# Paired query and key tails, sums of squares on ScalarE, and the first norm's statistics and rows moved within a turn

### What does this kernel compute?

```python
def _L0_attn_ref(x, W_qkv, b_qkv, W_proj, b_proj):
    qkv = x @ W_qkv + b_qkv
    q, k, v = jnp.split(qkv, 3, axis=-1)
    q = q.reshape(b, HEADS, n, HIDDEN)      # k and v alike
    energy = jnp.einsum('bhqd,bhkd->bhqk', q, k)
    attn = jax.nn.softmax(energy, axis=-1) / scaling
    out = jnp.einsum('bhal,bhlv->bhav', attn, v)
    return out.reshape(b, n, HEADS * HIDDEN) @ W_proj + b_proj

def _L0_ffn_ref(x, gate_w, w13, w2, norm_w):
    probs = jax.nn.softmax(xf @ gate_w.T, axis=-1)
    top_p, top_i = jax.lax.top_k(probs, TOP_K)
    # each pick gets the next slot of its expert, up to cap
    buf = jnp.zeros((E * cap + 1, Dx), x.dtype).at[safe].set(x_rep)
    z = 2.0 * buf
    z = z * jax.lax.rsqrt(jnp.mean(z * z, axis=-1, keepdims=True) + EPS) * norm_w
    g, u = jnp.split(z @ w13, 2, axis=-1)
    y = buf + silu(g) * u @ w2              # gathered back, weighted by top_p

h = _L0_tok_ref(x, W, b, cls_tok, pos_emb); h = concatenate([h, txt])
h = h + _L0_attn_ref(_layernorm(h), ...)
h = h + _L0_ffn_ref(_layernorm(h), ...)
```

### What was edited?

The last 64 of the 192 channels of the queries and keys (tails) of two neighbouring ring banks are copied together: two copies of 64 x 330 on each of ScalarE and VectorE for a pair of banks, in place of four of 64 x 165. For that the weight columns are put in another order, and both banks are freed after the second. The sums of squares for the RMS norm go from VectorE to ScalarE. The statistics of the first norm go from step 8 to behind the second query chunk, and GpSimd forms its rows behind the scatter. Picks are chosen earlier, counting comes before the first query chunk, and the seventh value product goes between queries and keys. 28 instead of 26 passes of the second projection come before the next scores.

```diff
--- before.py
+++ after.py
@@ -77,14 +77,13 @@
                 uses += routing[0:1] if s == 5 and follows else []
                 uses += routing[1:2] if s == 6 and follows else []
                 uses += y[0:1] if s == 9 else []
-                uses += [v[s - 4]] if s >= 4 and leads else []
-            uses += q[0:1] if leads else []
-            uses += routing[2:] if follows else []
-            uses += q[1:] + k + v[7:] if leads else []
-            return uses + y[1:]
+                uses += [v[s - 4]] if 4 <= s < 10 and leads else []
+            if not leads:
+                return uses + routing[2:] + y[1:]
+            return uses + (routing[2:] if follows else []) + q + v[6:7] + k + v[7:] + y[1:]
 
         self.lists = {
-            "before": xt + v[:4] + q + k + v[4:],
+            "before": xt + v[:4] + q + v[4:5] + k + v[5:],
             "first": turn(False, True),
             "mid": turn(True, True),
             "last": turn(True, False),
@@ -158,8 +157,9 @@
         def sem(name):
             return persistent.enter_context(nc.semaphore(name))
 
-        bank = [persistent.enter_context(nc.psum_tensor(f"bank{n}", [128, 512], F32)) for n in range(8)]
-        ring = bank[:GB]
+        ring_banks = persistent.enter_context(nc.psum_tensor("ring_banks", [128, GB, 512], F32))
+        ring = [ring_banks[:, n, :] for n in range(GB)]
+        bank = ring + [persistent.enter_context(nc.psum_tensor(f"bank{n}", [128, 512], F32)) for n in range(GB, 8)]
         score_bank = bank[5:7]
         probs_t_bank = bank[7]
 
...
@@ -450,6 +454,14 @@
             if part == "after":
                 begin += uses.size("last")
             return ring[(begin + uses.lists[part].index(name)) % GB]
+
+        def tail_banks(part, kind, n):
+
+
+            begin = {"before": 0, "first": uses.size("before")}.get(part, uses.size("before") + uses.size("first"))
+            first = (begin + uses.lists[part].index((kind, n - 1))) % GB
+            assert first + 1 < GB
+            return ring_banks[:, first:first + 2, 2 * SP:2 * SP + S].rearrange("p k s -> p s k")
 
         def carried(eng, row, carrier):
 
...
@@ -747,7 +761,7 @@
 
             def rms_scale(b):
 
-                wait(z_squares, b + 1)
+                wait(z_squares, b * 2 + 2)
                 ss, v, y, t, u = (rms[:, k, :] for k in range(5))
                 step(nc.gpsimd.tensor_scalar(v, ss, 4.0 / D, RMS_EPS, ALU.mult, ALU.add))
                 step(nc.gpsimd.tensor_tensor(y, v, minus_half[0:T0, 0:2], ALU.pow))
@@ -823,14 +837,14 @@
                 normed(7, i)
                 if follows:
                     rms_scale(i - 1)
+                if follows:
+                    rank(i - 1)
+                    scatter(i - 1)
                 if two_follow:
                     ln1_start(i + 2)
                     step(rs_polish(0), carry=True)
                     for t in range(2):
                         ln1_apply(t)
-                if follows:
-                    rank(i - 1)
-                    scatter(i - 1)
                 return step.n
 
             pads = [q_h[:, :, ROWS:], q_l[:, ROWS:], q_l1[:], o_l1[:], k_h[:, ROWS:], k_l[:, ROWS:], k_hl[:, ROWS:],
...
@@ -955,13 +969,17 @@
 
             def qk_high(i, part, kind, n):
                 src = use(part, i, (kind, n))
-                src = src[:, 0:3 * SP].rearrange("p (k s) -> p k s", k=3)
+                src = src[:, 0:2 * SP].rearrange("p (k s) -> p s k", k=2)
                 main, pair = (q_h[:, 0, :], q_h[:, 1, :]) if kind == "q" else (k_h, k_hl)
-                r = pair[:, 0:ROWS].rearrange("p (s j) -> p j s", j=HEADS)
-                pairs = main[:, 0:ROWS].rearrange("p (s j) -> p s j", j=HEADS)
-                nc.scalar.copy(pairs[:, :, 2 * n:2 * n + 2], src[:, 0:2, 0:S].rearrange("p k s -> p s k"))
-                nc.scalar.copy(r[0:64, 2 * n, :], src[0:64, 2, 0:S])
-                nc.scalar.copy(r[0:64, 2 * n + 1, :], src[64:128, 2, 0:S]).then_inc(ring_act, 1)
+                by_token = lambda t: t[:, 0:ROWS].rearrange("p (s j) -> p s j", j=HEADS)
+                last = nc.scalar.copy(by_token(main)[:, :, 2 * n:2 * n + 2], src[:, 0:S, :])
+                if n % 2:
+                    a.wait_ge(main_low, (0 if part == "before" else i * 4 + 4) + 2 * (kind == "k") + n // 2 + 1)
+                    ends = tail_banks(part, kind, n)
+                    for half in range(2):
+                        js = slice(2 * (n - 1) + 2 * half, 2 * (n - 1) + 2 * half + 2)
+                        last = nc.scalar.copy(by_token(pair)[0:64, :, js], ends[64 * half:64 * half + 64])
+                last.then_inc(ring_act, 1)
 
             def xt_high(i, part, b):
                 src = use(part, i, ("xt", 0))[:, 0:2 * S].rearrange("p (k s) -> p k s", k=2)
...
@@ -982,6 +1000,12 @@
                 src = use(part, i, ("zt", 0))[:, 0:2 * S].rearrange("p (k s) -> p k s", k=2)
                 nc.scalar.copy(z_t[:, 0, :], src[:, 0])
                 nc.scalar.copy(z_t[0:D1, 1, :], src[0:D1, 1]).then_inc(ring_act, 1)
+
+            def squares(b):
+                a.wait_ge(z_ready, b + 1)
+                for t in range(2):
+                    nc.scalar.activation(square[:, t, :], z_row[:, t, 0:D], ACT.Square,
+                                         accum_out=rms[:, 0, t:t + 1]).then_inc(z_squares, 1)
 
             def route_exps(b):
                 a.wait_ge(route_sub, b + 1)
@@ -1040,12 +1064,15 @@
                         o_high(i, part, s - 3)
                     if s == 5 and follows:
                         zt_evac(part, i, i - 1)
-                    if s >= 4 and leads:
+                        squares(i - 1)
+                    if 4 <= s < 10 and leads:
                         v_evac(i, part, i + 1, s - 4)
                 if leads:
-                    for kind in "qk":
-                        for n in range(4):
-                            qk_high(i, part, kind, n)
+                    for n in range(4):
+                        qk_high(i, part, "q", n)
+                    v_evac(i, part, i + 1, 6)
+                    for n in range(4):
+                        qk_high(i, part, "k", n)
                     v_evac(i, part, i + 1, 7)
 
             a.wait_ge(pads_ready, 2)
...
@@ -1224,18 +1254,20 @@
 
             def qk_low(i, part, kind, n):
                 src = use(part, i, (kind, n))
-                src = src[:, 0:3 * SP].rearrange("p (k s) -> p k s", k=3)
+                src = src[:, 0:2 * SP].rearrange("p (k s) -> p s k", k=2)
                 hm, lm, pair = (q_h[:, 0, :], q_l, q_h[:, 1, :]) if kind == "q" else (k_h, k_l, k_hl)
-                by_chunk = lambda t: t[:, 0:ROWS].rearrange("p (s j) -> p j s", j=HEADS)
+                by_token = lambda t: t[:, 0:ROWS].rearrange("p (s j) -> p s j", j=HEADS)
                 js = slice(2 * n, 2 * n + 2)
-                by_token = lambda t: t[:, 0:ROWS].rearrange("p (s j) -> p s j", j=HEADS)[:, :, js]
-                nc.vector.tensor_tensor(by_token(lm), src[:, 0:2, 0:S].rearrange("p k s -> p s k"), by_token(hm).bitcast(F32), ALU.subtract)
-                r = by_chunk(pair)
-                for k in range(2):
-                    j = 2 * n + k
-                    dst = by_chunk(q_l1)[0:64, j, :] if kind == "q" else r[64:128, j, :]
-                    last = nc.vector.tensor_tensor(dst, src[64 * k:64 * k + 64, 2, 0:S], r[0:64, j, :].bitcast(F32), ALU.subtract)
-                last.then_inc(ring_dve, 1)
+                last = nc.vector.tensor_tensor(by_token(lm)[:, :, js], src[:, 0:S, :], by_token(hm)[:, :, js].bitcast(F32), ALU.subtract)
+                if n % 2 == 0:
+                    last.then_inc(main_low, 1)
+                else:
+                    ends = tail_banks(part, kind, n)
+                    for half in range(2):
+                        js = slice(2 * (n - 1) + 2 * half, 2 * (n - 1) + 2 * half + 2)
+                        dst = by_token(q_l1)[0:64, :, js] if kind == "q" else by_token(pair)[64:128, :, js]
+                        last = nc.vector.tensor_tensor(dst, ends[64 * half:64 * half + 64], by_token(pair)[0:64, :, js].bitcast(F32), ALU.subtract)
+                    last.then_inc(ring_dve, 2)
 
             def v_low(i, part, n):
 
...
@@ -1411,12 +1434,11 @@
                     if follows:
                         if s == 7:
                             choose_likelihood(i - 1)
+                            choose_most(0)
                         if s == 8:
-                            choose_most(0)
                             choose_first(0)
+                            choose_most(1)
                         if s == 9:
-                            choose_most(1)
-                        if s == 10:
                             choose_first(1)
                             choose_weights()
                     if s >= 3:
@@ -1425,23 +1447,21 @@
                         route_logits(part, i, i - 1)
                     if s == 9:
                         first_tokens(i, part)
```

(60 more changed lines are left out.)

### What did one profiled run look like?

How to read it: one execution, slowest core, us unless ns; L and a number is a source line. 1 busy time by engine, 2 the same in 40 slices (tenths; PEclk the granted TensorE clock), 3 DMA queues, 4 the chain that set the end, 5 groups by cost and what they waited for, 6 DMA issues and landing times.

```text
span 2187.7 us, 59387 instructions
## 1 busy us (share of the span) xinstructions
PE 1977.0 (90%) x17550; PEld 1877.8 (86%) x17550; DVE 1606.8 (73%) x5773; ACT 1188.7 (54%) x3994; POOL 1222.8 (56%) x2823
## 2 busy tenths in 40 slices
PE   3378999999999999999999999999997599999997
PEld 3367898999989899998989999899996499999997
DVE  3444888888888888888888888888876477777774
ACT  2343666566566656656665665666564255555553
POOL 0221666666666666666666666666656245555444
PEclk9686999999999999999999999999999699999999
DMA  9467444544454454444445544544453244444432
GB/s 201 85 193 202 127 124 118 135 123 114 116 135 117 118 136 125 114 115 132 121 118 132 130 112 115 132 122 118 128 132 83 57 76 75 74 74 74 74 48 25
DMA packets 306911, 248.89 MB, mean 114 GB/s; under 512 B 87010, under 2 KB 299585, under 8 KB 306801
## 3 DMA queue, kind: packets, MB, share of 16 engines
q1 hardware_dynamic: 249788, 217.03, 38.6%
q0 software_dynamic: 41984, 19.26, 6.7%
q10 hardware_dynamic: 15093, 12.03, 2.0%
HBM read 121.13 MB, written 108.18 MB: 105 GB/s over the span
## 4 chain that ended last, share of the span: by engine, by line
PE 33%; POOL 30%; issue 23%; DVE 5%; ACT 3%; DMA 3%; POOLq 2%; SPq 0%; ACTq 0%; DVEq 0%
PE bank L1609 29%; POOL slot_rows L783 8%; POOL probs_n L807 4%; POOL probs_n L806 3%; POOL tick L685 2%; PE bank L1774 2%; POOL rs L727 2%; ACT probs L994 2%; DMA bias_raw<-in_L_attn_b_qkv 1%; POOL x_norm L745 1%; PE bank L1907 1%; POOL x_norm L746 1%; POOL rms L753 1%; POOLq L479 1%; POOL out_rows L888 1%
## 5 line engine op out<-in xcount | busy, mean ns | idle before, releaser
L806 POOL TENSOR_TENSOR probs_n<-probs,row_inv 83x128 f32<-83x128 f32 x512 | 207.8, 406 | 245.3 <-DVE row_inv L1336 244.2
L994 ACT ACTIVATE probs<-bank,neg_max 83x165 f32<-83x165 f32 x512 | 197.9, 391 | 192.2 <-DVE neg_max L1331 189.5
L888 POOL DMA_INDIRECT out_rows<-y_out,token_i x128 | 205.6, 1607 | 86.6 <-issue 74.9
L783 POOL DMA_INDIRECT slot_rows<-z_row,slot_i x128 | 220.6, 1724 | 40.3 <-issue 37.3
L1609 PE MATMUL bank<-xt_h,wq_h 128*128 128x166 f32 x768 | 213.3, 278 | 2.0 <-DVE o_l L1352 2.0
L1609 PE MATMUL bank<-xt_l,wq_hb 128*128 128x166 f32 x768 | 213.4, 278 | 0.0
L1609 PE MATMUL bank<-xt_h,wq_l 128*128 128x166 f32 x768 | 213.2, 278 | 0.0
L1609 PE MATMUL bank<-xt_h,wq_hl 128*128 128x166 f32 x768 | 213.1, 278 | 0.0
L1774 PE MATMUL bank<-ident,probs_n 83*128 83x83 f32 x1024 | 142.5, 249 | 77.0 <-DVE pt_h L1343 54.3
L1609 PE MATMUL bank<-xt_l,wq_h 128*128 128x166 f32 x768 | 212.0, 276 | 0.0
L807 POOL TENSOR_TENSOR probs_n<-probs,row_inv 83x126 f32<-83x126 f32 x512 | 211.2, 413 | 0.0
(11 more groups left out here) (257 smaller groups left out, 8140.8 us busy)
## 6 DMA issues: line engine op xcount, KB each, us to landing
v_rows<-v_out SPq DMA_DIRECT2D x128, 288.0 KB, 2.6
v_rows<-v_out SPq DMA_DIRECT2D x128, 240.0 KB, 3.5
v_h<-v_rows SPq DMA_DIRECT2D x64, 384.0 KB
v_l<-v_rows SPq DMA_DIRECT2D x64, 384.0 KB
v_rest<-v_rows SPq DMA_DIRECT2D x192, 126.0 KB
q_h<-q_h SPq DMA_DIRECT2D x32, 330.0 KB, 3.5
slot_rows<-empty_row ACTq DMA_DIRECT2D x8, 1313.0 KB
zs_in<-slot_rows SPq DMA_DIRECT2D x32, 328.2 KB
```

What stands on the lines that cost most here:

```text
L783: pool.indirect_dma_start(out=slot_rows, out_offset=bass.IndirectOffsetOnAxis(ap=slot_i[0:m, t, k:k + 1], axis=0), in_=z_row[0:m, t, :], i ...
L806: nc.gpsimd.tensor_tensor(probs_n[:, g % 2, t, 0:KEYS], main, inv.to_broadcast([T0, KEYS]), ALU.mult)
L888: pool.indirect_dma_start(out=out, out_offset=bass.IndirectOffsetOnAxis(ap=token_i[:, c, t:t + 1], axis=0), in_=y_out[:, c % 2, t, :], in_ ...
L994: nc.scalar.activation(probs[:, g % 3, t, 0:S], src[:, t, 0:S], ACT.Exp, bias=neg_max[:, g, t:t + 1], accum_out=row_sum[:, g, t:t + 1]).th ...
```

### How long did it take before?

| | |
|---|---|
| median of 3 runs | 2191.11 us (2191.01 to 2192.65) |
| profiled execution, its own time | 2189.47 us |
| span of the profile | 2187.7 us |
| TensorE, matmuls (PE) | 1977.0 us busy, 90% |
| VectorE (DVE) | 1606.8 us, 73% |
| ScalarE (ACT) | 1188.7 us, 54% |
| GpSimd (POOL) | 1222.8 us, 56% |
| mean granted TensorE clock | 0.968 of full |

### Did it help?

New time over old: 1.0188, so slower.

The changed kernel takes 2231.82 us (median of 4 runs, 2228.68 to 2238.17), the kernel before, run beside it, 2191.06 us. The ratio is 1.0188, with a 95% interval of 1.0165 to 1.0211: the change made the kernel 40.8 us slower.

A forecast was written before the change was run, and what follows sets the result against it. The prediction took TensorE to bound the attention stage. GpSimd 1.1 us late per turn, less 0.6 us counted back, gave 0.5 us per turn, 15 us in all: 2206 us, range 2172 to 2240 us.

The forecast's parts named there:

- TensorE bounds the stage: Attention stage: TensorE is busy 46.16 of about 48 us per turn; better order can return at most 1.84 us.
- the shorter copies lie off the path: Query and key products: TensorE busy 2.00 of 2.00 us, VectorE 1.44, ScalarE 1.64, so saved tail copies lie off the path.
- GpSimd late by 1.1 us per turn: Between turns: 4.77 us of statistics polish and rows enter a 2.23 us gap, 2.5 us late, less 1.4 us.
- how much sooner the scatter starts: GpSimd between turns: earlier counting was estimated to start the scatter 1.4 us sooner, leaving 1.1 us late per turn.
- A gain of 0.6 us, or a small loss: Where TensorE idles 0.62 us: a choosing step moves ahead, squares leave earlier; 0.6 us per turn counted back.
- The scatters get faster with VectorE emptier: All four scatters take 1.40 us, rows are ready in time, 0.9 us back in 30 turns: 2165 us; chance of faster 0.29.
- The sum: GpSimd's 1.1 us late less 0.6 us back: 0.5 us per turn, 15 us in all, 2206 us.

### Why the prediction had the direction but not the size

- **The main cause.** Two things that moved within VectorE's queue hold up TensorE, about 0.65 us each in every turn of the attention stage (one turn handles one sequence). One choosing step of the routing, put a step earlier, delays the low part of the transposed probabilities, and TensorE's wait for it at the last head grows from 0.62 to 1.27 us: with it alone put back the changed kernel fell from 2231.8 to 2209.5 us, and with it alone made early the kernel before rose to 2216.8 us. The statistics of the first norm, behind the second query chunk, stand in the chain of the paired tails (the last 64 of the 192 channels of queries and keys, copied for two banks at once): with the statistics alone put back the kernel took 2210.1 us, with the tails alone unpaired 2215.0 us. With choice and tails both put back it took 2186.1 us, 0.25% less than the kernel before. The kernel was 40.8 us slower by the change, and putting both back returned 45.7 us.
- **TensorE bounds the stage, and the shorter copies lie off the path.** That the shorter copies save nothing agrees with the runs: paired, with the statistics put back, the kernel took 2210.1 us with VectorE busy for 1475.9 us; unpaired, with the statistics left where the change puts them, 2215.0 us with 1574.9 us, and the intervals of the two ratios to the kernel before overlap. But the prediction put the pairing at nothing, since TensorE was busy 2.00 of 2.00 us there, and here it failed. It left out the order that pairing brings: two banks freed together, and each engine waiting for the other. With the statistics in that chain, 60 key passes took 7.32 us in place of 6.66.
- **GpSimd late by 1.1 us per turn, as the main loss.** This step failed. In the changed kernel GpSimd's rows of the first norm, now behind the scatter, end just as the first scaling can start, 3.05 us behind the first scores as before, and TensorE's waits for GpSimd's scaled probabilities hardly grew (8.3 us in 25 waits against 7.9 in 24). The mechanism is real: with the rows behind the scatter as the only change the kernel took 2297.8 us. The mis-sized term was how much sooner the scatter starts, estimated at 1.4 us. With the choosing step and the tails put back, where these two delays are gone, the scatter's slots came 2.3 us sooner and the rows were 0.14 us late. In the changed kernel itself they came 1.0 us sooner (18.15 us behind the start of the last head's scaling, 19.18 before), and the two losses put off the next turn's scores by 1.3 us.
- **A gain of 0.6 us, or a small loss, where TensorE idled 0.62 us.** This failed in sign. The prediction named the choosing step that moves ahead of that place, and the row had VectorE at 1.83 of 2 us there, yet it counted a gain, from the squares that leave the turn long before. The step's three operations come ahead of the copies and the low part for which TensorE waits. TensorE then idled 1.26 us of such a 2 us window, and the step cost 22 us. The Trainium skill, PSUM — Partial Sum Buffer, section "Engine vs sequencer instructions", says that VectorE's queue is strictly first in, first out. The trace agrees: the seventh head's rest is started on VectorE 3.59 us behind the sixth's (1023.98 and 1027.57), with the choosing step between them, and 2.88 us behind it in the kernel before (1001.64 and 1004.52).
- **The scatters get faster with VectorE emptier**, given as the strongest way to a faster kernel. They didn't: 1720 ns on average against 1724, with VectorE 129.8 us less busy.
- **The sum.** 0.5 us per turn were forecast and 1.3 measured. That the kernel got slower was right by luck: the reason given was not the one that held, and the forecast 15 us agree with nothing that was found.

### What carries over to other kernels?

An engine with idle time may still be the one that others wait for: before an operation is moved within its queue, find what stands behind it there and who waits for that, and read the wait at that place, not the busy share. Batching two copies saves busy time but frees two buffers at the later moment and can chain two engines; it was free here until 0.95 us of other VectorE work came between two pairs. When parts of a change help and harm, put each back alone, and then together: here two small moves hid a rest that is slightly faster.

### What did the runs show of the hardware that was not expected?

- TensorE's clock fell behind short waits. With GpSimd's rows of the first norm behind the scatter as the only change, TensorE was busy 2.89 of 2.89 us at full clock, then 1.74 of 3.24 us and 2.00 of 3.05 us, the longest single wait among them 1.50 us. Then the granted clock was 0.50, with the passes of the scores 0.34 us long in place of 0.24 and started every 0.14 us in place of 0.08. The mean clock of that run was 0.934, against 0.968 before. The Trainium skill, TensorE: Matmul & The Clock Gate, Part 1: The HAM clock gate, gives the gate's two states as 1.2 and 2.4 GHz, set by how busy TensorE has been; the trace agrees, with 0.50 and 1.00 of full.
- So lateness cost more than its length: in that run GpSimd's first scaling came 5.26 us behind the turn's first scores, against 3.05 before. These 2.2 us in 31 turns would be about 69 us, and the run took 105 us more. How much of the rest is the clock was not separated.
- Two tails of 64 x 330 take 1.22 to 1.24 us on VectorE or ScalarE for queries and 0.95 to 1.01 us for keys of the same shape. What makes the query tails slower was not tried.
